# Filler matmuls on TensorE ahead of its waits for VectorE in the small layers of a 12-layer network

## The edit

`keep_busy(bank, n)` issues n matmuls of a 128x128 f16 unit matrix against the same matrix repeated four times (512 columns), into a PSUM bank whose content nothing reads at that time. It is called before TensorE's wait at the entry of the eight layers that are not cross-attention (n = 9), and before eight more waits inside l0a, l1f, l2a, l3a and l3f (n = 9 to 60). Nothing else is changed; 417 such matmuls are added, and none of their results is used.

```diff
--- before.py
+++ after.py
@@ -194,7 +194,15 @@
                 last = nc.tensor.transpose(dst[:, i * 128:i * 128 + 128], src[:, i * 128:i * 128 + 128], ident)
             return last
 
+        def keep_busy(bank, n):
+
+            for _ in range(n):
+                nc.tensor.matmul(ps[:, bank, :].rearrange("p (a b) -> p a b", a=4), ident16[:, :],
+                                 bc(ident16[:, :], 1, 4), start=True, stop=True)
+
         def enter_pe(S):
+            if S.layer not in ("l0x", "l2x", "l3x", "l1x"):
+                keep_busy(7, 9)
             S.eng.wait_ge(*S.at("dve", "xn"))
             transposes(ps[:, 0, :], xn[:, :], 2).then_inc(*S.sig("xnT"))
             S.eng.wait_ge(*S.at("dve", "xnT"))
@@ -1040,6 +1048,7 @@
             for i, name in enumerate(("wq", "wk", "wv")):
                 last = mm(ps[:, 1 + i, 0:256], [(xnT[:, c, :], Wk(l, name, 2)[:, c, :]) for c in range(2)])
             last.then_inc(*S.sig("qkv"))
+            keep_busy(7, 40)
             S.eng.wait_ge(*S.at("dve", "rot"))
             transposes(ps[:, 0, :], rot, 4).then_inc(*S.sig("qkT"))
             S.eng.wait_ge(*S.at("dve", "Qh"))
@@ -1047,6 +1056,7 @@
                 last = mm(psf[:, h * 128:h * 128 + 128],
                           [(Qh[:, h * 128:h * 128 + 128], qkT[:, 256 + (h // 8) * 128:384 + (h // 8) * 128])])
             last.then_inc(*S.sig("scores"))
+            keep_busy(7, 56)
             S.eng.wait_ge(*S.at("dve", "At"))
             transposes(psf[:, 2048:], At, 8).then_inc(*S.sig("AtT"))
             S.eng.wait_ge(*S.at("dve", "AtT"))
@@ -1915,6 +1926,7 @@
                 last = mm(psf[:, h * 128:h * 128 + 128],
                           [(Qh[:, h * 128:h * 128 + 128], kTt[:, (h // 8) * 128:128 + (h // 8) * 128])])
             last.then_inc(*S.sig("scores"))
+            keep_busy(7, 58)
             S.eng.wait_ge(*S.at("dve", "soft"))
             transposes(psf[:, 2048:], Sc, 16).then_inc(*S.sig("AtT"))
             S.eng.wait_ge(*S.at("dve", "AtT"))
@@ -2002,6 +2014,7 @@
                 last = mm(psf[:, 2048 + g * 128:2176 + g * 128],
                           [(w[:, c, 1024 + g * 128:1152 + g * 128], xnT[:, c, :]) for c in range(2)])
             last.then_inc(*S.sig("qkv"))
+            keep_busy(1, 60)
             S.eng.wait_ge(*S.at("dve", "ksoft"))
             transposes(psf[:, 0:], kT3, 8).then_inc(*S.sig("k"))
             S.eng.wait_ge(*S.at("dve", "k"))
@@ -2107,11 +2120,13 @@
                    ).then_inc(hv_done, 1)
             values(0, 0)
             values(1, 1)
+            keep_busy(0, 50)
             with pe.Fori(1, 8) as i:
                 pe.wait_ge(hv_mul, i * 2 - 1)
                 values(i * 2, 0)
                 pe.wait_ge(hv_mul, i * 2)
                 values(i * 2 + 1, 1)
+            keep_busy(0, 22)
             S.eng.wait_ge(*S.at("dve", "rope"))
             transposes(psf[:, 0:], qr, 16).then_inc(*S.sig("qkT"))
             S.eng.wait_ge(*S.at("dve", "qkT"))
@@ -2121,6 +2136,7 @@
                 last = mm(psf[:, place4(h):place4(h) + 128], [(qkT4[r:r + 64, m * 128:m * 128 + 128],
                                                           qkT4[r:r + 64, 1024 + m * 128:1152 + m * 128])])
             last.then_inc(*S.sig("scores"))
+            keep_busy(7, 50)
             S.eng.wait_ge(*S.at("dve", "soft"))
             transposes(psf[:, 0:], Sc4, 16).then_inc(*S.sig("AtT"))
             S.eng.wait_ge(*S.at("dve", "AtT"))
```

## The computation

```
x = x + L0_xattn(layernorm(x), ctx)   # 12544 x 192 context
x = x + L0_attn(layernorm(x))         # 8 heads, differential softmax, rotary
x = x + L0_ffn(layernorm(x))          # 8 experts
x = x + L1_xattn(layernorm(x), ctx)
x = x + L1_attn(layernorm(x))         # cumulative-sum correction, gate
x = x + L1_ffn(layernorm(x))          # top-8 product keys, gathered rows
x = x + L2_xattn(layernorm(x), ctx)
x = x + L2_attn(layernorm(x))         # 16 heads, causal softmax
x = x + L2_ffn(layernorm(x))          # top-k tokens
x = x + L3_xattn(layernorm(x), ctx)
x = x + L3_attn(layernorm(x))         # linear attention, two softmaxes
x = x + L3_ffn(layernorm(x))          # gated-head attention, then MLP
```

## Baseline

| what | value |
|---|---|
| time, median of 3 runs | 3232.45 us |
| the profiled execution, its time / its span | 3236.39 us / 3234.6 us |
| mean granted TensorE clock over the span | 0.888 |
| PE busy / DVE busy | 2508.6 us / 1717.2 us |
| PE share of the chain that ended last / DVE share | 55% / 26% |

### Profiler output for the unedited kernel

The page is one execution under the profiler, slowest core; times in us unless marked ns, Lnnn a source line. Parts: engine busy times, 40 slices in busy tenths (PEclk is TensorE's granted clock), DMA queues, the critical chain, the costliest instruction groups (busy, mean ns, idle before and its releaser), DMA issues.

```text
span 3234.6 us, 56767 instructions
## 1 busy us (share of the span) xinstructions
PE 2508.6 (78%) x21348; PEld 1570.5 (49%) x21348; DVE 1717.2 (53%) x2172; ACT 1536.8 (48%) x1927; POOL 500.1 (15%) x346
## 2 busy tenths in 40 slices
PE   5887996747887403887999999999954776999446
PEld 2333554633366302332777776777753332555225
DVE  6997674278733565998232222222335999000553
ACT  4886892034643000111666666666611776996000
POOL 1220000000000071000333333333301221000000
PEclk8998996689999555999999999999976998999778
DMA  4557882450000252111222222222203555775232
GB/s 158 177 182 174 203 206 67 146 200 28 0 1 0 90 168 73 43 43 43 68 71 70 73 66 70 73 70 70 62 5 127 163 174 151 146 149 136 41 76 93
DMA packets 197377, 319.79 MB, mean 99 GB/s; under 512 B 49132, under 2 KB 141192, under 8 KB 195992
## 3 DMA queue, kind: packets, MB, share of 16 engines
q1 hardware_dynamic: 192152, 301.54, 33.3%
q0 software_dynamic: 5120, 16.78, 1.8%
HBM read 265.14 MB, written 53.12 MB: 98 GB/s over the span
## 4 chain that ended last, share of the span: by engine, by line
PE 55%; DVE 26%; issue 10%; ACT 4%; POOL 2%; DMA 1%; DVEq 1%; SPq 0%; ACTq 0%; POOLq 0%
PE ps L205 26%; PE ps L876 12%; PE ps L523 5%; PE ps L514 5%; DVE big L578 4%; DVE newmax L953 4%; DVE big L588 3%; POOL big L1894 2%; PE ps L1461 2%; PE ps L194 1%; ACT big L431 1%; PE ps L1161 1%; PE ps L2140 1%; PE ps L477 1%; DVE big L640 1%
## 5 line engine op out<-in xcount | busy, mean ns | idle before, releaser
L205 PE MATMUL ps<-big 128*128 128x512 f16 (+6 forms) x3820 | 795.3, 351 | 69.3 <-POOL big L696 49.7
L205 PEld LDWEIGHTS ps<-big 128*128 128x128 f16 (+3 forms) x3820 | 373.3, 109 | 391.0 <-issue 124.2
L975 DVE TENSOR_TENSOR big<-big 128x1024 f16<-128x1024 f32 x196 | 240.1, 1225 | 587.8 <-ACT big L795 587.8
L876 PE MATMUL ps<-big 128*128 128x193 f16 x4704 | 424.3, 246 | 0.0
L431 ACT ACTIVATE big<-ps 128x1024 f32<-128x1024 f32 x392 | 400.4, 1024 | 43.1 <-PE ps L514 16.4
L876 PEld LDWEIGHTS ps<-big 128*128 128x128 f16 x4704 | 398.0, 97 | 46.8 <-DVE big L975 0.5
L999 POOL TENSOR_TENSOR big<-big 128x578 f16<-128x578 f32 x196 | 291.2, 1487 | 806.9 <-ACT big L801 806.9
L794 ACT ACTIVATE big<-ps 128x1024 f16<-128x1024 f32 x196 | 200.7, 1024 | 308.2 <-PE ps L205 308.2
L578 DVE TENSOR_REDUCE big<-ps 128x896 f32 (+1 forms) x224 | 242.8, 1084 | 15.8 <-PE ps L477 11.3
L523 PE MATMUL ps<-big 128*17 128x128 f32 x6272 | 247.1, 275 | 5.1 <-DVE big L640 1.4
L514 PE MATMUL ps<-big 98*128 98x256 f16 x1568 | 238.6, 275 | 2.7 <-ACT big L431 2.7
(11 more groups left out here) (410 smaller groups left out, 2649.0 us busy)
## 6 DMA issues: line engine op xcount, KB each, us to landing
big<-in_ctx_tiles SPq DMA_DIRECT2D x196, 289.0 KB, 2.8
big<-keys_split SPq DMA_DIRECT2D x336, 112.0 KB
values<-big SPq DMA_DIRECT2D x28, 952.0 KB, 6.8
big<-values SPq DMA_DIRECT2D x56, 476.0 KB
keys_split<-big SPq DMA_DIRECT2D x56, 448.0 KB, 3.5
big<-in_ctxT SPq DMA_DIRECT2D x42, 448.0 KB, 6.8
big<-in_ctxR SPq DMA_DIRECT2D x42, 448.0 KB, 5.9
big<-in_l0f_w SPq DMA_DIRECT2D x16, 1024.0 KB, 7.6
```

Source lines behind the costliest of these rows:

```text
L205: last = nc.tensor.matmul(out, a, b, start=(i == 0), stop=(i == len(pairs) - 1))
L876: last = nc.tensor.matmul(ps[:, 4 + j // 2, j % 2 * 193:j % 2 * 193 + 193], part[:, u, j * 128:j * 128 + 128], src[:, 384:577], start=Fals ...
L975: nc.vector.tensor_tensor(Pl[:, u, :], P[:, u, :], Ph[:, u, :], ALU.subtract).then_inc(lo_done, 1)
```

## Timing with the edit

Run time stayed within half a per cent, down by 0.42%.

The changed kernel takes 3215.85 us against 3229.89 us before (medians of 12 runs each): the ratio of the two kernels' times is 0.9958, 95% interval 0.9946 to 0.9969, so about 13.6 us are gained. That is outside the predicted range, and about a third of the 38 us forecast. The profiled execution of the changed kernel took 3222.27 us with a span of 3220.4 us; over the whole span its granted TensorE clock is 0.906 where it was 0.888.

The account below looks back on a forecast made before the run. VectorE and TensorE take turns in the small layers, so TensorE's bursts, near 1.2 GHz, lie on the path that sets the end. Savings summed over eight layers to 38.5 us, giving 3194 us, range 3176 to 3215.

Parts of the forecast that it names:

- The full clock shortens the bursts on the path: Small layers: TensorE bursts lie on the path near 1.2 GHz; at the full clock each should shrink by about 45%.
- The fillers fit into their waits: l2a: 58 matmuls take about 12.6 us of a 16.37 us wait; layer entries: nine take 3.9 of 4.41 us.
- the way in which it could have become slower: Fillers at 1.2 GHz, 0.43 us each, overrun six long waits by 5 to 9 us: 3278 us; chance of slower 0.04.
- A pause of 2 to 4 us behind the filler keeps the first burst fast: Behind fillers: 2 to 4 us of remaining idleness should keep the first burst fast, as two transposes took 0.44 us after 4.41.
- Later bursts profit partly: Bursts after the first behind a filler stay fast only partly; thin work of 16 columns may lose the clock as it runs.
- The sum: Savings in us: l0a about 6.5, l0f 2, l1a 2.5, l1f 5.5, l2a 7, l2f 1, l3a 6, l3f 8; together 38.5.
- the 1.7 us forecast for q/k/v: l2a: the q/k/v burst was to fall from 3.50 to 1.8 us, part of that layer's 7 us.

## Looking back

### Why the prediction was wrong in size

The direction was right and the size was not: 13.6 us gained of 38 forecast.

- **The full clock shortens the bursts on the path.** Right. TensorE's bursts in the small layers ran mostly at 1.2 GHz (granted clock 0.58 in l2a), and at the full clock a wholly slow burst took a bit over half: the attention values of l2a fell from 7.01 to 3.80 us in a kernel that filled the wait ahead of them as well. Bursts that were slow in part gained less, as the queries of l1f in the changed kernel, 10.22 to 7.41 us.
- **The fillers fit into their waits.** Right. 58 of them took 12.68 us of a wait of 16.5; nine took 2.10 to 3.57 us of waits of about 4.0 to 5.1. None ran past VectorE's result in the changed kernel, so the way in which it could have become slower did not come about.
- **A pause of 2 to 4 us behind the filler keeps the first burst fast.** This is the step that failed. The change's seven longer fillers (22 to 60 matmuls, ahead of waits inside the layers) ended 3.15 to 3.85 us before VectorE's result, and of the seven bursts behind them five were no faster than before: in l2a 58 fillers, a pause of 3.85 us, then 16 transposes in 3.68 us (3.67 before), and the layer gained 0.00 us. Taking the seven longer fillers out altogether left 3220.43 us, ratio 0.9974, and the same 3.68 us. Running them to 0.35 to 0.61 us before the data made all seven bursts fast (1.96 us for those 16 transposes). The forecast leaned on two transposes that took 0.44 us after 4.41 us of idleness; but the burst right behind them, 3.50 us, was slow already in the kernel before, and nine fillers ahead of them did not change it: at the full clock nine last 2.11 us and leave 2.48. Nor were those two transposes typical. At the other seven entries of the small layers in the same trace the two transposes took 0.69 us, as in l3a, behind the same idleness:

```profile
2978.55 0.69 PE L194 MATMUL ps<-consts,xn 128*128 128x128 f32 x2 [4.41 <-DVE xn L176]
```

- **Later bursts profit partly.** Mis-sized. The sum took 7 us for l2a, 6 for l3a and 8 for l3f, which needs the later bursts at the full clock as well. Each stands behind another wait for VectorE, 1.4 to 4.8 us with TensorE idle. With the longer fillers run to the end and nothing in those short waits the kernel took 3210.88 us (0.9943); with 4 to 18 fillers in thirteen of the short waits as well it took 3192.37 us (0.9885, interval 0.987 to 0.99). That is the size of the forecast, 38 us, from a kernel that covers far more of the waits, and it is not met term by term, so that the sum agrees is partly luck. l0a, l2a and l3a gained 6.3, 7.0 and 7.3 us there (forecast 6.5, 7 and 6), l1f and l3f 9.4 and 10.8 (5.5 and 8), but l1a 0.2 of 2.5, and l0f was 3.5 us longer instead of 2 shorter. In l2a the 1.7 us forecast for q/k/v never came: they took 3.49 to 3.68 us in every kernel with fillers, 3.50 before. In the changed kernel l1a gained 0.24 us, its two transposes at the entry, and the matmuls right behind them stayed at 2.08.

The main cause of the measured 13.6 us, then: the change keeps the clock only where a filler happens to run up to the next burst. With the seven longer fillers removed and only those of nine left, about 8 us of it remain (ratio 0.9974, interval 0.9961 to 0.9987). l1f gains most, 4.1 us in the profiled execution of either kernel: its nine ahead of the queries began at the slow clock, lasted 3.39 us in the changed kernel and ended 0.65 us before the data, and the queries fell from 10.22 to 7.41 us. l0a's and l2f's at the entry, also begun slowly, lasted 3.57 and 3.46 us and ended 1.10 and 1.15 us before the data, and their q/k/v and first matmuls fell from 5.49 to 4.54 and from 2.07 to 1.62 us. The shares of single layers are loose: l3a gained 3.0 us with the fillers of nine alone and 1.3 with all of them. The seven longer ones, 336 of the 417 matmuls, add about 5 (0.9974 to 0.9958, intervals that overlap, so this share is not clear of noise). The missing 25 us were lost where TensorE stood idle again, behind the longer fillers and in the short waits between the bursts: filling both took the ratio from 0.9958 to 0.9885, filling the short waits alone to 0.9922, closing the pauses alone to 0.9943.

The Trainium skill, "TensorE: Matmul & The Clock Gate", section "HAM oscillation — how this bites in real kernels", describes bursts of about 2 us with waits for DMA between them, after each of which the array is back at the slow clock. This case agrees in part: in l2a of the kernel before, the bursts behind waits for VectorE of 16.37 and 2.45 us were slow (3.67 and 7.01 us), but the two transposes behind 4.41 us of idleness took 0.44 us, at the full clock. The same page, section "Loop structure matters more than you think", notes beside a copy out of PSUM by VectorE "doesn't break PE warmth", for a loop whose next matmuls follow at once; where they depend on the copy, as here, a wait of 2.45 us for it let the clock fall within the next burst (5.64 us against 3.80 with the wait filled).

What stays open: why a pause of 3.8 us costs the clock in most cases and not in all (in l2a 16 transposes took 3.68 us behind 3.85 us of it in one kernel and 1.97 behind 3.86 in another). The tail of l0x, before any filler, also took 13.68 us in the profiled run of the kernel before and 10.47 to 11.60 in those of the changed kernel and of the five other kernels with fillers, and l0x as a whole was 1.7 to 4.8 us shorter in these six; nothing in the change bears on it, and no run isolates it. How much of the 13.6 us lies in such layers without fillers is therefore not shown.

### What to carry to other kernels

When TensorE is kept busy through a wait, what counts is how little of the wait is left at its end, and that every later wait on the same chain is covered too: count the bursts that really start within a microsecond or two of dense work, and price only those. A number of fillers that was sized at the slow clock lasts half as long at the full one; size it at the full clock, from the wait in the trace, and accept that it overruns a little when the clock is slow (here four fillers took 1.91 us instead of 1.03). Price it by the median of several executions: a layer with unchanged fillers varied by 5 us between profiles.

### What the runs showed of the hardware

- How often a burst kept the full clock fell with the pause ahead of it. With 0.34 to 0.61 us left behind a filler of 35 to 75 matmuls all 14 bursts of the two profiled kernels sized so were fast; with 1.86 to 2.12 us five of seven; with 3.15 to 3.86 us, in two kernels, four of 14 wholly and two more in part. The length of the pause alone does not decide it: 3.84 us lost the clock and 3.86 us kept it in one and the same execution.
- A burst can lose the full clock on its way. l0f's first 64 matmuls of 16 columns began at the full clock in the changed kernel, behind a filler, a pause of 1.56 us and two transposes; here are the first 14 of them, the last 23, and 32 further on:

```profile
592.53 0.70 PE L1174 MATMUL ps<-zeros 128*128 128x256 f32 x2 [0.59 <-DVE xnT L189]
593.06 1.63 PE L213 MATMUL ps<-xnT,big 128*128 128x16 f32 x14
...
599.76 5.07 PE L213 MATMUL ps<-xnT,big 128*128 128x16 f32 x23
...
610.24 3.64 PE L213 MATMUL ps<-xnT,big 128*128 128x16 f32 x32
```

 The first 14 took 0.12 us each and the last 23 took 0.22; all 64 took 11.77 us, 13.67 in the kernel before. The same matmuls between ones of 256 columns, further on in the layer, took 0.11. Whether it was their thinness or the short waits ahead of them that cost the clock, no run separates; in l2a 32 matmuls of 16 columns kept it with the wait ahead of them filled (3.80 us).
